# POOL's addition of the output bias to x is moved behind the maximum of the node scores

## The diff under test

The addition of 0.5 to the bias and the four additions of the result to the four groups of x leave their place behind the last reciprocal deviations. They now stand behind the maximum of the node scores over the partitions, and ahead of the sum of their exponentials. The waits ahead of each addition are for all normalisations and all stored groups of x at once. The copies of `stage_row` and the maximum now come ahead of them in POOL's order.

```diff
--- before.py
+++ after.py
@@ -281,19 +281,6 @@
                     load_adj_quarter(b, q)
             for g in range(NG):
                 group_rstd(NG + g)
-            pool.wait_ge(vec_loaded, 64)
-
-            nc.gpsimd.tensor_scalar(bias_bc[:, :], bias_bc[:, :], 0.5, None, ALU.add).then_inc(xbias_ready, 1)
-            pool.wait_ge(xbias_ready, 1)
-            for g in range(NG):
-
-                xs = x_sb[:, g * GT:(g + 1) * GT, :]
-                pool.wait_ge(z_ready, NG + g + 1)
-                if g == NG - 1:
-                    pool.wait_ge(x1_kept, NG)
-                nc.gpsimd.tensor_tensor(xs, xs, bias_bc[:, :].unsqueeze(1).broadcast_to([P, GT, D]), ALU.add
-                                        ).then_inc(xbias_ready, 1)
-
             def stage_row(i, s):
                 nc.gpsimd.tensor_copy(hs_hi[:, s, :, :], hh_hi[:, :, bass.ds(i * P, P)].bitcast(f32))
                 nc.gpsimd.tensor_copy(hs_lo[:, s, :, :], hh_lo[:, :, bass.ds(i * P, P)].bitcast(f32)
@@ -305,6 +292,17 @@
 
             pool.wait_ge(vmax_s, 1)
             nc.gpsimd.partition_all_reduce(v_gmax[:, :], v_max[:, :], P, RED.max).then_inc(vgmax_s, 1)
+            pool.wait_ge(vec_loaded, 64)
+
+            nc.gpsimd.tensor_scalar(bias_bc[:, :], bias_bc[:, :], 0.5, None, ALU.add).then_inc(xbias_ready, 1)
+            pool.wait_ge(xbias_ready, 1)
+            for g in range(NG):
+
+                xs = x_sb[:, g * GT:(g + 1) * GT, :]
+                pool.wait_ge(z_ready, 2 * NG)
+                pool.wait_ge(x1_kept, NG)
+                nc.gpsimd.tensor_tensor(xs, xs, bias_bc[:, :].unsqueeze(1).broadcast_to([P, GT, D]), ALU.add
+                                        ).then_inc(xbias_ready, 1)
             pool.wait_ge(vexp_s, 1)
             nc.gpsimd.partition_all_reduce(v_gsum[:, :], v_sum[:, :], P, RED.add).then_inc(vgsum_s, 1)
             with pool.Fori(2, NT // 2) as i:
```

## The program it belongs to

```python
h = jnp.maximum(_layernorm(x, axis=-1), 0.0)
x = x + _L0_gnn_ref(h, adj, adj, ...)             # first block, ends in a sigmoid
h = jnp.maximum(_layernorm(x, axis=-1), 0.0)      # second block from here
node_att = jax.nn.softmax(h @ node_w, axis=0)     # over all 2048 nodes
he = h @ edge_w
e = jnp.where(adj > 0, he @ he.T, NEG_BIG)
edge_att = jax.nn.softmax(e, axis=1)
x = x + adj * (node_att * edge_att) @ (h @ weight) + bias
```

## Where the time went without the edit

| what | before |
| --- | --- |
| median of 3 runs (lowest to highest) | 458.61 us (457.63 to 458.61) |
| profiled execution: span of its instructions | 453.3 us |
| profiled execution: its own device time | not recorded |
| mean granted TensorE clock | 0.996 |
| PE busy | 425.5 us, 94% |
| DVE busy | 298.7 us, 66% |
| ACT busy | 247.3 us, 55% |
| POOL busy | 46.9 us, 10% |
| PE's share of the chain that ended last | 88% |

### Profiler output for the unedited kernel

One profiled execution on the slowest core, in us unless ns is written; L12 is line 12 of the kernel. 1 busy time (PEld: TensorE's weight loads), 2 busy tenths in 40 slices (PEclk: granted clock), 3 DMA queues, 4 the chain that ended last, 5 costly groups with the idle time before them and its releaser, 6 DMA issues.

```text
span 453.3 us, 7623 instructions
## 1 busy us (share of the span) xinstructions
PE 425.5 (94%) x2856; PEld 389.0 (86%) x2856; DVE 298.7 (66%) x583; ACT 247.3 (55%) x326; POOL 46.9 (10%) x77
## 2 busy tenths in 40 slices
PE   0499999999999999999889999999999999999996
PEld 0399999999999999998677888888888888888885
DVE  2586489998997997988975545544445555444453
ACT  0245498887886876836536554334545543344431
POOL 0321000110100040010631000000000000000000
PEclk9999999999999999999989999999999999999999
DMA  7663024542453330000501404122140503223000
GB/s 232 185 187 93 1 54 134 142 137 93 115 163 93 93 93 0 2 1 0 188 0 28 158 13 150 59 105 104 30 172 6 196 12 106 103 77 132 3 9 25
DMA packets 18355, 39.59 MB, mean 87 GB/s; under 512 B 2592, under 2 KB 7968, under 8 KB 16288
## 3 DMA queue, kind: packets, MB, share of 16 engines
q1 hardware_dynamic: 8800, 22.55, 14.1%
q0 software_dynamic: 8448, 16.78, 12.8%
q10 hardware_dynamic: 1088, 0.00, 0.1%
HBM read 37.23 MB, written 2.10 MB: 87 GB/s over the span
## 4 chain that ended last, share of the span: by engine, by line
PE 88%; DVE 5%; issue 5%; ACT 1%; POOL 0%; DVEq 0%; ACTq 0%; POOLq 0%
PE ps L203 27%; PE ps L951 13%; PE ps L854 7%; PE ps L855 7%; PE ps L955 7%; PE ps L869 7%; PE ps L871 7%; PE ps L870 7%; PE ps L938 6%; PE ps L812 2%; DVE em L503 1%; DVE stage_lo L510 1%; DVE z_sb L503 1%; DVE hh_lo L694 1%; ACT stage_hi L326 0%
## 5 line engine op out<-in xcount | busy, mean ns | idle before, releaser
L951 PE MATMUL ps<-s_hl,pt_hi 128*128 128x512 f32 x256 | 93.0, 402 | 0.0
L454 ACT CAST pt_hi<-ps 128x512 fp32r<-128x512 f32 x64 | 34.5, 591 | 105.9 <-PE ps L938 105.9
L869 PE MATMUL ps<-ab_hi,e_hi 128*128 128x258 f32 x256 | 72.4, 283 | 0.0
L870 PE MATMUL ps<-ab_lo,e_hi 128*128 128x256 f32 x256 | 72.1, 282 | 0.0
L871 PE MATMUL ps<-ab_hi,e_lo 128*128 128x258 f32 x256 | 72.1, 281 | 0.0
L955 PE MATMUL ps<-s_hl,pt_lo 128*128 128x256 f32 x256 | 69.2, 280 | 0.0
L854 PE MATMUL ps<-ab_hi,adj_ring 128*128 128x258 f32 x256 | 61.8, 282 | 0.0
L855 PE MATMUL ps<-ab_lo,adj_ring 128*128 128x258 f32 x256 | 61.8, 282 | 0.0
L951 PEld LDWEIGHTS ps<-s_hl,pt_hi 128*128 128x128 f32 x256 | 48.2, 188 | 10.3
L718 DVE CUSTOM_DVE_ANT_0 em<-ps,mask 128x1024 f32<-128x1024 f32 x32 | 39.1, 1221 | 23.8 <-issue 22.1
L955 PEld LDWEIGHTS ps<-s_hl,pt_lo 128*128 128x128 f32 x256 | 48.1, 188 | 0.6
(11 more groups left out here) (118 smaller groups left out, 772.0 us busy)
## 6 DMA issues: line engine op xcount, KB each, us to landing
adj_ring<-in_adj_t_dram POOLq DMA_DIRECT2D x16, 1024.0 KB, 5.5
mask<-in_adj_dram SPq DMA_DIRECT2D x16, 1024.0 KB, 4.8
x_sb<-in_x_dram SPq DMA_DIRECT2D x4, 512.0 KB, 8.0
out_dram<-o_sb SPq DMA_DIRECT2D x16, 128.0 KB, 1.7
w_raw<-in_L_gnn_W_sa_dram SPq DMA_DIRECT2D x1, 256.0 KB, 5.3
a_bc<-in_L_gnn_a_sa_dram SPq DMA_DIRECT2D x1, 256.0 KB, 5.7
w_raw<-in_L_gnn_W_gcnb_dram SPq DMA_DIRECT2D x1, 256.0 KB, 6.4
w_raw<-in_L_gnn_edge_w_dram SPq DMA_DIRECT2D x1, 256.0 KB, 5.6
```

The lines of the kernel that those rows point to most:

```text
L869: nc.tensor.matmul(ps[:, t, 0:DX], hi, ab_hi[:, j, 0, 0:DX], start=(j == 0), stop=False)
L870: nc.tensor.matmul(ps[:, t, 0:D], hi, ab_lo[:, j, 0, 0:D], start=False, stop=False)
L951: return nc.tensor.matmul(ps[:, 6 + s, :], pt_hi[:, s, j, :], s_hl[:, j, :, :], start=(j == 0), stop=(j == NT - 1))
```

## Forecast, written ahead of the run

The prediction took PE to bound the kernel at the end, but PE to wait for DVE where the change acts. 458.6 - 5.4 + 0.4 = 453.6 us, range 452.4 to 456.8 us.

## Measured

The kernel now needs 1.3% more time.

The changed kernel takes 464.14 us (median of 4 runs, 462.84 to 464.88) against 458.61 us before (457.63 to 458.81): the medians differ by 5.53 us, and the ratio is on record as 1.0129 (95% interval 1.0115 to 1.0144), so the kernel became slower. The profiled execution took 462.84 us, with a span of 461.2 us and a mean granted clock of 0.989. The forecast 453.6 us (452.4 to 456.8) is missed on the wrong side.

The account below looks back on a forecast made before the run.

Parts of the forecast that it names:

- The gain: DVE's last normalisation: without POOL's additions beside it, PE's idle 3.69 us and 1.7 us of clock come back, 5.4 us.
- The added time: After the maximum POOL needs 10.4 us before it sums the exponentials, until about 257 us on the old time axis.
- The slack: DVE asks for the sum at 255.59 us but waits for PE until 259.65 us; ending near 257.3 us costs nothing.
- 0.4 us of the gain: At the sum: taken off in case it exceeds its recorded 0.39 us or DVE's short SBUF instructions are held up.
- The forecast's way to the slower side: DVE's scaling of the maximum blocked by five POOL instructions; DVE, ACT, PE stand 10.4 us; net 5 us lost; slower 0.06.
- its starting point: End of the maximum's record at 246.40 us, from which POOL's 10.4 us were counted.

## Review

### Why the prediction was wrong

The main cause: the additions were put between two reductions over the partitions, and POOL has to change its code to go from a reduction to an addition and back, which cost 14.0 us ahead of the sum that DVE waits for. The changed kernel shows 8.03 us of idle time ahead of the additions and 5.97 us ahead of the sum, besides 10.4 us of additions. DVE, which needs the sum before it finishes the first row, waited 15.74 us, PE 9.52 us, and PE came back at a granted clock of 0.50. With the additions ahead of both reductions instead the kernel took 449.63 us against 454.93 us before on the same chip: no loss, and the whole gain.

Point by point:

- The gain was forecast at 5.4 us, from additions no longer beside DVE's last normalisation. Right, mechanism and size: that normalisation fell from 6.26 to 1.37 us, and the stage became 5.54 us shorter. The Trainium skill, "SBUF — State Buffer", section "Who interferes with whom", says that VectorE and GpSimd share one pair of ports under an exclusive lock. The trace agrees for this form, and shows where it ends: subtractions that read PSUM kept their lengths beside the additions (1.23 and 0.68 us).
- The added time was forecast as 10.4 us of additions between the maximum and the sum, so that the sum would end near 257.3 us on the time axis of the kernel before, in time for a DVE that waits for PE until 259.65 us. This is the step that failed. The additions took 10.4 us, but the forecast put nothing for the two changes of code around them: from the end of the maximum (243.21 us) to the end of the sum (268.04 us) the trace has 24.8 us = 8.0 + 10.4 + 6.0 + 0.4. The slack itself was judged rightly: with the additions ahead of both reductions and 10.46 us of copies between them the kernel took 450.09 us, against 449.63 us without the copies, and PE did not wait for the sum.
- 0.4 us of the gain were taken off in case the sum took longer than its record. In place of these 0.4 us stand 11 us: 9.52 us of PE waiting and 1.5 us of clock. The latter is read from PE's transposes: in the changed kernel the ones after the wait start 10.84 us before the next row's first, with the additions ahead of both reductions 9.31 us.

```profile
272.19 1.97 PE L936 MATMUL ps<-ident,em 128*128 128x128 f32 x8 [9.52 <-DVE pt_lo L729]
...
283.03 1.03 PE L936 MATMUL ps<-ident,em 128*128 128x128 f32 x8
```

```profile
260.19 1.03 PE L936 MATMUL ps<-ident,em 128*128 128x128 f32 x8
...
269.50 1.03 PE L936 MATMUL ps<-ident,em 128*128 128x128 f32 x8
```

  The first fence is the changed kernel, the second the one with the additions ahead of both reductions; each has the transposes in question and the first ones of the next row.
- The forecast's way to the slower side, at 463.6 us, came within 0.6 us of the measured time by luck. It wanted DVE's small scaling of the maximum blocked by the additions; that ran at 243.54 us in 0.14 us, and the additions began only at 251.24 us.
- The kernel before had the sign: its maximum came 5.92 us after POOL's last copy with "issue" as the reason, although its input was ready 4.9 us earlier:

```profile
240.98 0.17 DVE L709 TENSOR_REDUCE v_max<-v_sb 128x1 f32<-128x16 f32 x1
```

```profile
239.70 0.40 POOL L299 CAST hs_lo<-hh_lo 128x256 fp32r<-128x256 f32 x1
246.02 0.38 POOL L307 PARTITION_ALL_REDUCE v_gmax<-v_max  x1 [5.92 <-issue]
```

  The forecast took the end of that maximum as its starting point and did not ask for the idle time. The Trainium skill, "GPSIMD Engine Reference", section "2.1 Instruction dispatch", states that the first call to a freshly loaded kernel (a routine of POOL) pays a code load of about 6 us that has no instruction in the profile. The traces agree for the reductions (5.45 to 7.98 us of idle time ahead of them in the six profiles); the way back to an addition took longer, 7.18 to 8.17 us.

Sum by the traces: -5.54 + 9.52 + 1.53 = +5.5 us; the medians differ by 5.53 us. So close an agreement is partly chance, since the profiled execution before was about 3.7 us shorter than its timed runs.

That the idle stretches are loads of code rests on the instruction `PseudoReloadLibraryIndex` in the compiled program. It stands at 17 places in the six kernels, with library 0 ahead of additions and of the first `affine_select`, and with library 1 ahead of reductions. At 16 of them the traces show 5.45 to 13.16 us of idle time, whatever the size of the operation behind it, and 0.33 us at the one where library 0 had also been the last of the program. What POOL does during a stretch is not recorded.

### What to carry to other kernels

Before an operation of POOL is moved, look at the kinds of its neighbours: an addition between two reductions over the partitions cost two idle stretches of 6 to 8 us here, even when it was a single 128x1 addition of 0.25 us, while copies cost only their own time. The compiled program shows each such change, as a reload instruction with the number of a library. Group POOL's operations by kind, and put a change of kind where POOL has nothing that others wait for. An idle time put down to "issue" ahead of a POOL operation is to be asked about before the operation is counted at its recorded length: it was a change of code ahead of the reductions, and a plain wait for DVE ahead of the additions where these stood before both reductions (2.95 us).

### What the runs showed of the hardware that was not expected

- POOL's change of kind has a price in both directions. From other work to a reduction it was 5.45 to 6.31 us ahead of the maximum in all six kernels, and 5.97 and 7.98 us ahead of the sum in the two with an addition between the reductions. From a reduction to an addition it was 8.03 us in the changed kernel, 8.17 us ahead of a single 128x1 addition, and 7.18 us with the additions behind the sum. 30 copies in between had none.
- The kind seems to outlast an execution. In the five kernels whose last such operation is a reduction (the one before, the changed one and the three with the additions ahead of both reductions), POOL's first `affine_select` came after 10.74 to 13.16 us of idle time, and PE started at 15.3 to 17.7 us. In the one with the additions behind the sum, where an addition is the last, it came after 0.33 us, and PE started at 11.14 us. The compiled program has a reload of library 0 there in all six. The rows of the changed kernel, and then of the one with the additions behind the sum:

```profile
14.38 0.28 POOL L259 TENSOR_SCALAR_AFFINE_SELECT ident<-ident 128x128 f32<-128x128 f32 x1 [13.16 <-issue]
...
17.73 1.97 PE L810 MATMUL ps<-ident,z_sb 128*128 128x128 f32 x8 [17.73 <-DVE z_sb L501]
```

```profile
1.55 0.29 POOL L259 TENSOR_SCALAR_AFFINE_SELECT ident<-ident 128x128 f32<-128x128 f32 x1 [0.33 <-issue]
...
11.14 1.97 PE L810 MATMUL ps<-ident,z_sb 128*128 128x128 f32 x8 [11.14 <-DVE z_sb L501]
```

  With it that kernel's gain adds up: 3.4 us at the head and 5.5 us up to the reduction to `v_max`, less 7.7 us lost in the first row steps, make 1.2 us, as the spans have it (452.1 against 453.3 us); the medians differ by 2.2 us (452.76 against 454.93 us). That the loaded code outlasts an execution rests on this one kernel and was not tested by itself, and it supposes that the execution ahead was of the same kernel, which the record does not say.
